# Graph attention on eight cores: edges loaded in half chunks, with a later last spread

### What is the reference?

```python
H = x @ W_fc + b_fc                                   # 8192 x 256
s_src, s_dst = H @ w_att[:256], H @ w_att[256:]
scores = s_src[:, None] + s_dst[None, :] + b_att
scores = where(adj > 0, scores, -1e9)                 # adj: 8192 x 8192 int32
alpha = softmax(scores, axis=1)
out = layernorm(x + alpha @ H)
```

### Which lines change?

Each chunk of edges is laid out in device memory as two pieces of 512 KB (tiles 0 and 1, tiles 2 and 3), each moved by its own transfer with its own semaphore. ScalarE waits for a piece before the first mask part that reads it; for chunk 0 VectorE does. A slot is still filled again only when all masks of its chunk are made. The last maximum is spread ahead of tile 3 of chunk 26, not tile 2. At chunk 28 ScalarE makes the upper parts of tiles 0 and 1, then the masks of tiles 0 and 1, the upper part of tile 2, the masks of tiles 2 and 3 and the upper part of tile 3. Before, it made only the first mask between the upper parts.

```diff
+PIECES = 2
+PT = JT // PIECES
+PW = PT * HW
...
-SPREAD_AT = (None, (1, 0), (3, 0), (6, 0), (12, 0), (18, 0), (22, 0), (26, 2))
+SPREAD_AT = (None, (1, 0), (3, 0), (6, 0), (12, 0), (18, 0), (22, 0), (26, 3))
...
-        def raw_there(n):
-            return raw_in[n % RAW], 16 * (n // RAW + (n % RAW > 0))
+        def raw_there(n, piece):
+            return raw_in[n % RAW][piece], 16 * (n // RAW + (n % RAW > 0))
+
+        def piece_at(piece):
+            return slice(piece * PW, (piece + 1) * PW)
...
-                    sp.dma_start(raw[:, n % RAW, :], adjT[b, h]).then_inc(raw_in[n % RAW], 16)
+                    for piece in range(PIECES):
+                        sp.dma_start(raw[:, n % RAW, piece_at(piece)], adjT[b, h, piece]).then_inc(raw_in[n % RAW][piece], 16)
...
             def to_mask(n, first=0, last=None):
-                if first == 0:
-                    act.wait_ge(*raw_there(n))
-                    if n >= MSK:
-                        act.wait_ge(mm_done, n - MSK + 1)
+                if first == 0 and n >= MSK:
+                    act.wait_ge(mm_done, n - MSK + 1)
                 for part in range(len(PART_AT[n]) - 1)[first:last]:
                     at = mask_part(n, part)
+                    if PART_AT[n][part] % PT == 0:
+                        act.wait_ge(*raw_there(n, PART_AT[n][part] // PT))
...
             for n, (b, h) in enumerate(CHUNKS):
-                if n == LAST_GROUP:
-                    to_mask(n, first=1)
-                elif n:
+                if n and n != LAST_GROUP:
                     to_mask(n)
...
                 if n + 1 == LAST_GROUP:
-                    half = JT // 2
-                    high(OPENED[n + 1], range(half))
-                    to_mask(n + 1, last=1)
-                    high(OPENED[n + 1], range(half, JT))
+                    b = OPENED[n + 1]
+                    high(b, (0, 1))
+                    to_mask(n + 1, last=2)
+                    high(b, (2,))
+                    to_mask(n + 1, first=2)
+                    high(b, (3,))
...
-            "adjT": np.ascontiguousarray(edges.transpose(2, 0, 4, 3, 1)).reshape(NB, HALVES, P, CW),
+            "adjT": np.ascontiguousarray(edges.transpose(2, 0, 3, 5, 4, 1)).reshape(NB, HALVES, PIECES, P, PW),
```

More of the change, by code:

```diff
@@ L160, in build @@
         bias_diag_set, bias_mm, bias_set = sem("bias_diag_set"), sem("bias_mm"), sem("bias_set")
-        raw0_in = sem("raw0_in")
+        raw0_in = [sem(f"raw0_in_{piece}") for piece in range(PIECES)]
         x_in = [sem(f"x_in{b}") for b in range(NB)]
-        raw_in = [sem(f"raw_in{s}") for s in range(RAW)]
+        raw_in = [[sem(f"raw_in{s}_{piece}") for piece in range(PIECES)] for s in range(RAW)]
         warm_set, const_set, ident_set = sem("warm_set"), sem("const_set"), sem("ident_set")
@@ L340, in _ @@
                 if n == 0:
-                    sp.dma_start(raw[:, 0, :], adjT[b, h]).then_inc(raw0_in, 16)
+                    for piece in range(PIECES):
+                        sp.dma_start(raw[:, 0, piece_at(piece)], adjT[b, h, piece]).then_inc(raw0_in[piece], 16)
                     for q in LOADED_AT[0]:
@@ L358, in _ @@
                             sp.wait_ge(gen_raw_used, n - 1)
-                        sp.dma_start(raw[:, n % 2, :], adjT[step % NB, h]).then_inc(gen_raw_in[n % 2], 16)
+                        for piece in range(PIECES):
+                            sp.dma_start(raw[:, n % 2, piece_at(piece)], adjT[step % NB, h, piece]).then_inc(gen_raw_in[n % 2], 16)
                 store(sp, slow, 0, RT, gen_stored)
@@ L651, in _ @@
                 if t == 0:
-                    dve.wait_ge(raw0_in, 16)
+                    dve.wait_ge(raw0_in[0], 16)
+                elif t == PT:
+                    dve.wait_ge(raw0_in[1], 16)
                 at = slice(t * HW, (t + 1) * HW)
@@ L742, in _ @@
                         b, n = s % NB, 2 * NB * h + s
-                        dve.wait_ge(gen_raw_in[n % 2], 16 * (n // 2 + 1))
+                        dve.wait_ge(gen_raw_in[n % 2], 16 * PIECES * (n // 2 + 1))
                         step(nc.vector.tensor_scalar(gen_on, raw[:, n % 2, :], 0.0, None, ALU.is_gt))
@@ L956 @@
         nodes = np.roll(x, -c * ROWS, axis=0).reshape(NB, JT, P, D)
-        edges = np.roll(adj[rows], -c * ROWS, axis=1).reshape(HALVES, HW, NB, JT, P)
+        edges = np.roll(adj[rows], -c * ROWS, axis=1).reshape(HALVES, HW, NB, PIECES, PT, P)
         own = {
             "x_nodes": np.ascontiguousarray(nodes.transpose(0, 2, 1, 3)).reshape(NB, P, XW),
-            "adjT": np.ascontiguousarray(edges.transpose(2, 0, 4, 3, 1)).reshape(NB, HALVES, P, CW),
+            "adjT": np.ascontiguousarray(edges.transpose(2, 0, 3, 5, 4, 1)).reshape(NB, HALVES, PIECES, P, PW),
         }
```

### Where does the old version spend its time?

How to read it: one execution, slowest core, us unless ns; L and a number is a source line. 1 busy time by engine, 2 the same in 40 slices (tenths; PEclk the granted TensorE clock), 3 DMA queues, 4 the chain that set the end, 5 groups by cost and what they waited for, 6 DMA issues and landing times.

```text
span 157.5 us, 3292 instructions; the slowest of 8 cores (154.7 to 157.5 us)
## 1 busy us (share of the span) xinstructions
PE 137.4 (87%) x1183; PEld 116.4 (74%) x1183; DVE 114.1 (72%) x396; ACT 114.2 (73%) x183; POOL 27.2 (17%) x52
## 2 busy tenths in 40 slices
PE   6977749938999897999997899996999999999950
PEld 6866538726888676888885788885888878788840
DVE  0469496597539299989897879974778798546791
ACT  3153669567998684979956999966997799864440
POOL 3400300500080000080000050033000700024261
PEclk9999999999999999999999999999999999999997
DMA  4899999999999999999999999999999994000037
GB/s 123 211 306 296 355 325 312 307 336 368 327 327 322 317 363 343 327 318 344 339 321 329 330 337 339 336 308 333 355 329 323 335 339 175 12 0 0 0 135 144
DMA packets 7651, 43.50 MB, mean 276 GB/s; under 512 B 848, under 2 KB 1104, under 8 KB 3536
## 3 DMA queue, kind: packets, MB, share of 16 engines
q1 hardware_dynamic: 7632, 43.26, 83.8%
HBM read 42.21 MB, written 1.05 MB: 275 GB/s over the span
## 4 chain that ended last, share of the span: by engine, by line
DMA 55%; PE 27%; ACT 10%; issue 3%; DVE 3%; SPq 1%; POOL 0%; ACTq 0%
DMA raw<-in_adjT 55%; PE banks L800 21%; ACT mask L449 7%; PE banks L256 4%; ACT G L429 3%; PE banks L241 1%; DVE mask L654 1%; DVE y L266 1%; DVE stats L271 1%; POOL rstd L284 0%; PE banks L793 0%; DVE y L302 0%; SPq L327 0%; SPq L330 0%; PE banks L786 0%
## 5 line engine op out<-in xcount | busy, mean ns | idle before, releaser
L800 PE MATMUL banks<-G,mask 128*128 128x257 f16 x1024 | 118.4, 273 | 12.9 <-ACT mask L449 10.8
L800 PEld LDWEIGHTS banks<-G,mask 128*128 128x128 f16 x1024 | 97.8, 97 | 31.4 <-issue 12.3
L449 ACT ACTIVATE mask<-raw,step_bias 128x1024 f16<-128x1024 int32 (+1 forms) x70 | 69.2, 1042 | 19.9 <-DMA raw<-in_adjT 19.8
L396 POOL TENSOR_TENSOR e<-euler,above 128x4 f32<-128x4 f32 (+1 forms) x15 | 18.2, 1226 | 101.7 <-DVE above L548 101.7
L563 DVE SCALAR_TENSOR_TENSOR G<-x_all,e,G 128x256 f16<-128x256 f32 x64 | 26.8, 480 | 7.4 <-ACT G L429 7.4
L429 ACT ACTIVATE G<-x_all,e 128x256 f16<-128x256 f32 x64 | 27.2, 496 | 2.7 <-POOL e L396 2.6
L521 DVE CUSTOM_DVE_ANT_0 junk_dve<-x_all,wd 128x256 bf16<-128x256 f32 x60 | 21.6, 420 | 2.0 <-DMA x_all<-in_x_nodes 2.0
L571 DVE TENSOR_SCALAR banks<-banks,e 128x257 f32<-128x257 f32 x28 | 11.7, 485 | 10.0 <-PE banks L800 6.2
L590 DVE TENSOR_TENSOR xsum<-xsum,x_all 128x1024 f32<-128x1024 f32 x14 | 17.1, 1219 | 0.0
L439 ACT ACTIVATE banks<-banks,e 128x257 f32<-128x257 f32 x28 | 10.6, 434 | 0.7 <-PE banks L800 0.6
L256 PE MATMUL banks<-consts,ZT 128*128 128x256 f32 x32 | 8.2, 382 | 0.0
(11 more groups left out here) (74 smaller groups left out, 61.6 us busy)
## 6 DMA issues: line engine op xcount, KB each, us to landing
raw<-in_adjT SPq DMA_DIRECT2D x32, 1024.0 KB, 17.0
x_all<-in_x_nodes SPq DMA_DIRECT2D x16, 512.0 KB, 17.9
out<-y SPq DMA_DIRECT2D x1, 512.0 KB, 3.0
consts<-in_W_att SPq DMA_DIRECT2D x1, 259.5 KB, 3.4
out<-y SPq DMA_DIRECT2D x1, 256.0 KB, 4.0
out<-y SPq DMA_DIRECT2D x2, 128.0 KB, 3.2
```

The source lines that it names most:

```text
L396: nc.gpsimd.tensor_tensor(e[:, cols], euler[:, 0:JT + with_factor], above[:, cols], ALU.pow).then_inc(e_set, 1)
L449: nc.scalar.activation(mask[:, n % MSK, at], raw[:, n % RAW, at], ACT.Sigmoid, bias=step_bias[:, 0:1], scale=200.0).then_inc(mask_set, 1)
L800: return nc.tensor.matmul(bank(h * IT + i)[:, 0:E1], mask[:, n % MSK, at:at + P], g_slot(b)[:, t, part, 0:E1], start=(b == 0 and t == 0 an ...
```

### How fast was the old version?

| | |
|---|---|
| median of 3 runs | 157.93 us (157.9 to 158.39) |
| profiled execution, its own time | 158.91 us |
| its span, slowest core | 157.5 us (all cores 154.7 to 157.5) |
| TensorE matmul busy | 137.4 us (87%) |
| ScalarE busy | 114.2 us (73%) |
| VectorE busy | 114.1 us (72%) |
| chain that ended last | transfer of edges 55%, TensorE 27%, ScalarE 10% |
| edge transfers | 32 of 1,024 KB, median 17.0 us from issue to landing |
| queue 1 | 7,632 packets, 43.26 MB |

### What did the forecast say?

The prediction took transfers to set the pace up to about 108 us, then TensorE to run almost without a gap. It summed 157.9 - 0.7 (halves) + 0.2 (smaller pieces) to about 157.4 us, range 156.2 to 159.2.

### Faster or slower?

Change in run time: +1.1%.

The change made the kernel slower: 159.34 us (159.06 to 159.71) against 157.92 us, ratio 1.0109, 95% interval 1.0073 to 1.0145. The profiled execution took 159.17 us of its own time, with a span of 157.8 us on its slowest core, core 7, as before.

What follows compares the result with a forecast made beforehand.

Steps and rivals of the forecast that it cites:

- Transfers set the pace until about 108 us: Whole kernel up to about 108 us: transfers keep their engines 99% busy at 337 GB/s; TensorE uses only what has landed.
- TensorE's gapless run from chunk 23 on: After the last stop, at chunk 23 (108.97 us), TensorE runs almost without a gap through nine chunks and the tail.
- The halves start chunk 23 up to 1.4 us sooner: At chunk 23 ScalarE begins once the first half megabyte lands, 1.56 us of transfer, so it starts up to 1.4 us sooner.
- 0.4 to 0.9 us of it reach the end, as the last maximum has only 0.4 us of slack and its nodes about 0.5 us: At chunk 28's new maximum: slack 0.4 us, block 15's nodes allow about 0.5 us earlier; 0.4 to 0.9 of 1.4 us gained.
- The chain: Before chunk 28: last scores, diagonal at 121.24, spread 121.65, weights 122.88, banks rescaled 124.92, low halves 126.78 us.
- A later spread makes the chain no shorter: Spreading the last maximum one tile later keeps TensorE from waiting for the diagonal, but does not shorten the chain to chunk 28.
- Smaller pieces cost 0.2 us: Edge transfers, twice as many at half the size, charged 0.2 us because two stretches ran at 337 and 336 GB/s.
- its strongest way to the other side: Smaller pieces cost 1.5% of the transfer rate, 1.6 us over 108 us, giving 158.9 us; chance of slower 0.31.

### Why was the prediction wrong?

The main cause: cutting each row of edges into two made every edge packet 4 KB in place of 8 KB, and that slowed the transfers of a kernel whose pace they set. Leaving aside a kernel with its transfers cut at partition 64, all kernels with 8 KB edge packets spent 130 to 131 us in packets and took in 333 to 335 GB/s from 20 to 115 us, and all with 4 KB spent 132.4 us or more and took in 329 GB/s or less (means over the cores). With 4 KB packets in whole-chunk transfers, and waits, spread and order as before, the kernel took 160.73 us against 157.48 (ratio 1.022). With 64 transfers but 8 KB packets, of even and of odd partitions, it took 157.45 us (0.999). So it is not the number of transfers, of semaphores or of issues.

One thing goes with the size of the packets and was not taken apart from it: the order in which memory is read. The changed kernel reads a 512 KB piece from end to end, the one with whole-chunk transfers takes two pieces 512 KB apart in turn, and one with the pieces 8 KB apart took 169.08 us. All three lose, in three different orders, while 8 KB packets of every other row cost nothing, which speaks for the size; but two 4 KB packets per row with the addresses in the order of before were not tried.

Point by point:

- *Transfers set the pace until about 108 us.* Right in kind, but it held longer than that. The forecast took TensorE's gapless run from chunk 23 on as a sign that the transfers no longer mattered. The nodes of blocks 14 and 15 and the edges of chunk 26 were still on their way, and the start of chunk 28 hung on them.
- *The halves start chunk 23 up to 1.4 us sooner.* Right in kind; the size depends on the core. On the slowest core it was 107.0 in place of 108.97 us, on the mean of the eight 106.6 in place of 107.1. Among kernels with 4 KB packets the gain is plain: with halves alone TensorE started chunk 23 at 106.6 us, with whole chunks at 109.4. The smaller packets had used most of it up by then. ScalarE's wait for edges fell from 19.8 to 15.7 us on the slowest core.
- *0.4 to 0.9 us of it reach the end, as the last maximum has only 0.4 us of slack and its nodes about 0.5 us.* The chain was the right one; the 0.5 us was not there, and the direction was wrong. On the slowest core of the kernel before, VectorE waited 1.97 us for the nodes of block 14, until 115.09, and then worked without a break up to the diagonal at 121.24. An earlier chunk 23 does not bring these nodes forward. In the changed kernel VectorE started on these nodes 1.4 us later on the mean of the cores, the diagonal 1.2 us later, and TensorE then waited about 0.8 us for the lower halves on each core. Chunk 28 started at 128.60 in place of 127.66 us on the slowest. Loading the last two node blocks a chunk earlier brought the diagonal 1.5 us forward and the time not at all (159.39 us). There chunk 26 started at 119.0 us on the mean, against 118.3 before the change, and the spread ahead of its last tile; which of the two held the end was not tried.
- *A later spread makes the chain no shorter.* Right: with the later spread and the new order alone the kernel took 157.82 us, ratio 1.002, from 0.9993 to 1.0051. The wait only moved. With the halves alone TensorE waited 1.2 to 1.8 us at the diagonal on every core; with the whole change it waited 0.4 us or less there and about 0.8 us at chunk 28.
- *Smaller pieces cost 0.2 us.* This is the term that was mis-sized. Time in packets rose by 1.8 us, 1.4%, of which the added completions are 0.3 us, and with whole-chunk transfers the loss was 3.3 us. The forecast compared two stretches, one with some node loads in 4 KB packets and one with none, 337 and 336 GB/s. Such stretches scatter by several GB/s, and only about a sixth of the bytes (two node blocks, 1 MB of 6.7) was of another kind in one than in the other. That comparison could not have shown a loss of 1.4%.

The trace of the kernel before gave a hint but no price. In its records the median packet took 309 ns for 8 KB and 159 ns for 4 KB, so two small ones take 318: 2.9% more for the same bytes. The means say the opposite: 398 and 190 ns, so two small ones take 381, 4% less. In the changed kernel the mean 4 KB packet took 199 ns.

The Trainium skill (DMA: Bandwidth & Descriptors, "Why small descriptors are slow (HBM only)") states a fixed overhead of about 3 cycles per packet over 32 bytes a cycle; an estimate from that page is 2 x 131 cycles against 259, 1.2% more, or 1.2 us on the 102 us that the edge packets took before. With 4 KB packets in whole-chunk transfers the time in packets grew by 1.8 us: this agrees in direction, and the trace shows somewhat more.

The prediction named this as its strongest way to the other side: 1.5% of the transfer rate, 158.9 us, with 0.31 on slower and 0.44 on faster. This is what came, the rate falling by 1.4%.

In sum, by the runs: small packets in whole-chunk transfers about +3.3 us (160.73 - 157.48), waiting by halves about -1.1 us (159.64 - 160.73, its interval not clear of zero, and with another order of reads), spread and order within 0.8 us of nothing. The whole change measured +1.4 us and halves alone +2.2 us (159.64 - 157.48); their intervals overlap. Why small packets cost 3.3 us when time in packets grows by 1.8 is only partly open: with whole-chunk transfers the last engine reported block 15's nodes 4.0 us after the typical one, in place of 2.3, so 1.7 us more of lag in that one execution. What makes one engine lag, and whether the 512 KB between the pieces has a part in it, was not tried.

### What carries over to other kernels?

Where transfers set the pace, price the packet and not the transfer. The times of packets in the trace of the kernel before may not settle it: here the medians said 2.9% more and the means 4% less. Time one run in which the rows are cut and nothing waits differently. To hand over half of a tile earlier, cut it so that the packets keep their size, if the order of the work allows; if a row must be cut, lay each piece out contiguously. And a busy TensorE does not mean that transfers have stopped to matter: look for the last wait on data that every later step stands behind. Read a gain of one or two microseconds over all cores: on one core it was 1.9 us here and on the mean 0.45.

### What did the runs show of the hardware?

- A transfer of 64 neighbouring partitions is slow. With each chunk in two transfers, cut at partition 64, the kernel took 211.25 us and an 8 KB packet 549 ns on the mean of the cores; with even and odd partitions 157.45 us and about 397 ns. The Trainium skill (DMA: Bandwidth & Descriptors, "The descriptor swizzle") says that partitions 0 to 63 are reached over the even ports and 64 to 127 over the odd ones; half of the ports for each transfer agrees with this pair of runs.
- 4 KB pieces that lie 8 KB apart in device memory cost 169.08 us, against 159.64 us when they lie side by side. The typical packet took 159 ns in both; the last engine fell 7.0 us behind the typical one at block 15's nodes.
- Sixteen more completions and one more issue for each of 32 chunks cost nothing that can be told from none: 157.45 us, ratio 0.999, from 0.9965 to 1.0023. In the records such a packet takes 9 ns.
